# One input load regrouped in a pairwise-product kernel: all of B in the head, pairs 1 to 7 behind it

## Chip, cores and metric

One Trainium2 chip, all 8 cores, the same program on each with its own 64 rows of the batch. The metric is the device time of the slowest core in microseconds (us). The kernel before takes 59.18 us, the median of 3 runs (59.01 to 59.34).

## What is computed

```python
# A, B: (512, 32, 64) float32, W: (32, 64, 64) float32
proj = jnp.einsum('bfe,fde->bfd', A, W)              # one 64x64 product per field f
p = proj[:, :, None, :] * B[:, None, :, :]           # every projected field times every field of B
return p.reshape(512, 32 * 32, 64)
```

The output is 512 x 1024 x 64 float32 numbers: 16.78 MB on each core, against 1.57 MB of input.

## The kernel before

A core works on 64 rows of the batch. The 32 fields are taken as 16 pairs. On the 128 partitions lie, for the products, 64 rows times the two halves of B (16 fields each), and for the projection the two fields of a pair, 64 elements each.

**Inputs.** `inputs_sb` holds one wide line per partition: pair 0 of A and W (`AW`, 128 floats), then B (`G * E`, 1024 floats), then pairs 1 to 15 of A and W (128 floats each). Three DMAs, issued one behind the other on SyncE's queue (L78 to L80), fill it in this order: `head` (pair 0 and the first half of B, 320 KB), `middle` (the second half of B and pairs 1 to 3, 448 KB), `far` (pairs 4 to 15, 768 KB). Each has a semaphore of its own.

**Projection (TensorE).** `GROUPS` splits the pairs in four groups: pair 0, pairs 1 to 3, pairs 4 to 7, pairs 8 to 15, each with PSUM banks of its own and one step of `proj_ready`. Groups 0 and 1 are computed by `quadrants`: four 64x64 products for one pair, two of them to fill the upper half of the PSUM partitions. Groups 2 and 3 use `a_twice`, a copy in which every row block of A stands twice, so that one product fills both halves. GpSimd makes that copy in one instruction (L94) once `far` has landed. TensorE waits for `head`, then `middle`, then the copy (L116).

**Products (VectorE).** `multiply` (L135) is one TENSOR_TENSOR from PSUM and B into `products_sb`. The work is cut into 17 pieces: pair 0 with the first half of B's fields, pair 0 with the second half, then one piece of double size for each of pairs 1 to 15. VectorE waits for `head` and group 0 before piece 0, for `middle` before piece 1 (L143), and for `proj_ready` before the first piece of each group. All products have room of their own in SBUF; nothing is ever reused.

**Stores.** ScalarE waits for each piece and issues its store (L88): 2 of 512 KB, then 15 of 1024 KB. SyncE waits for all of them at the end.

Loads and stores run on the same 16 DMA engines of the core.

Of the kernel before, what the change touches and what calls it, by code (L numbers as in the profile page):

```python
# [9 lines left out]
P = 128  # L10
E = 64
# [4 lines left out]
G = 16  # L16
HEAD_G = 8
PAIRS = 16
ROWS = 64
# [1 line left out]


AW = ROWS + E
IN_HEAD = AW + HEAD_G * E
NEAR_PAIRS = 3
IN_MIDDLE = AW + G * E + NEAR_PAIRS * AW
IN_ALL = AW + G * E + (PAIRS - 1) * AW

# [6 lines left out]
DOUBLED = 4  # L35


def piece_spans():

    spans, at = [], 0  # L40
    for _, g0, g1 in PIECES:
        spans.append((at, at + 2 * (g1 - g0) * E))
        at = spans[-1][1]
    return spans


def projected_pairwise_products(nc, head, middle, far, out):
    SPANS = piece_spans()

    with ExitStack() as ctx:  # L50
        def sb(name, shape):
            return ctx.enter_context(nc.sbuf_tensor(name, shape, F32))

        def sem(name):
            return ctx.enter_context(nc.semaphore(name))

        inputs_sb = sb("inputs_sb", [P, IN_ALL])
        b_sb = inputs_sb[:, AW:AW + G * E]
        aw_sb = inputs_sb[:, AW + G * E:].rearrange("p (j c) -> p j c", c=AW)

        a_twice = sb("a_twice", [P, PAIRS - DOUBLED, 2, ROWS])
        products = sb("products_sb", [P, SPANS[-1][1]])

        ps_proj = ctx.enter_context(nc.psum_tensor("ps_proj", [P, len(GROUPS), 2, PSUM_BANK], F32))

        head_loaded = sem("head_loaded")
        middle_loaded = sem("middle_loaded")
        far_loaded = sem("far_loaded")
        a_doubled = sem("a_doubled")
        proj_ready = sem("proj_ready")  # L70
        products_ready = sem("products_ready")
        stored = sem("stored")

        block = ctx.enter_context(nc.Block())

        @block.sync
        def _(sp):
            sp.dma_start(inputs_sb[:, 0:IN_HEAD], head[:, :]).then_inc(head_loaded, 16)  # L78
            sp.dma_start(inputs_sb[:, IN_HEAD:IN_MIDDLE], middle[:, :]).then_inc(middle_loaded, 16)
            sp.dma_start(inputs_sb[:, IN_MIDDLE:], far[:, :]).then_inc(far_loaded, 16)  # L80
            sp.wait_ge(stored, 16 * len(PIECES))

        @block.scalar
        def _(act):
            for n, (a, z) in enumerate(SPANS):
                act.wait_ge(products_ready, n + 1)
                place = out[a * P:z * P].rearrange("(p c) -> p c", p=P)
                act.dma_start(place, products[:, a:z]).then_inc(stored, 16)  # L88

        @block.gpsimd  # L90
        def _(pool):
            pool.wait_ge(far_loaded, 16)
            once = aw_sb[:, DOUBLED - 1:, 0:ROWS].rearrange("p j (o r) -> p j o r", o=1)
            nc.gpsimd.tensor_copy(  # L94
                a_twice[:, :, :, :],
                once.to_broadcast([P, PAIRS - DOUBLED, 2, ROWS])).then_inc(a_doubled, 1)

        @block.tensor
        def _(pe):
            def quadrants(q, k, aw):  # L100

                for h in range(2):
                    rows = slice(h * E, (h + 1) * E)
                    for half in range(2):
                        last = nc.tensor.matmul(  # L105
                            ps_proj[half * ROWS:(half + 1) * ROWS, q, h, k * E:(k + 1) * E],
                            aw[rows, 0:ROWS], aw[rows, ROWS:AW], start=True, stop=True)
                return last

            pe.wait_ge(head_loaded, 16)  # L110
            quadrants(0, 0, inputs_sb[:, 0:AW]).then_inc(proj_ready, 1)
            pe.wait_ge(middle_loaded, 16)
            for k, j in enumerate(GROUPS[1]):
                last = quadrants(1, k, aw_sb[:, j - 1, :])
            last.then_inc(proj_ready, 1)
            pe.wait_ge(a_doubled, 1)  # L116
            for q in (2, 3):
                for k, j in enumerate(GROUPS[q]):
                    for h in range(2):
                        rows = slice(h * E, (h + 1) * E)  # L120
                        last = nc.tensor.matmul(  # L121
                            ps_proj[:, q, h, k * E:(k + 1) * E],
                            a_twice[rows, j - DOUBLED, :, :].rearrange("p o r -> p (o r)"),
                            aw_sb[rows, j - 1, ROWS:AW], start=True, stop=True)
                last.then_inc(proj_ready, 1)

        @block.vector
        def _(dve):
            def multiply(n, q, k):
                _, g0, g1 = PIECES[n]  # L130
                a, z = SPANS[n]
                shape = [P, 2, g1 - g0, E]
                proj = ps_proj[:, q, :, k * E:(k + 1) * E].rearrange("p h (o e) -> p h o e", o=1)
                b = b_sb[:, g0 * E:g1 * E].rearrange("p (o g e) -> p o g e", o=1, e=E)
                nc.vector.tensor_tensor(  # L135
                    products[:, a:z].rearrange("p (h g e) -> p h g e", h=2, e=E),
                    proj.to_broadcast(shape), b.to_broadcast(shape),
                    ALU.mult).then_inc(products_ready, 1)

            dve.wait_ge(head_loaded, 16)  # L140
            dve.wait_ge(proj_ready, 1)
            multiply(0, 0, 0)
            dve.wait_ge(middle_loaded, 16)  # L143
            multiply(1, 0, 0)
            for q in (1, 2, 3):
                dve.wait_ge(proj_ready, q + 1)
                for k, j in enumerate(GROUPS[q]):
                    multiply(j + 1, q, k)
# [39 lines left out]
```

## Time and profile before

| | us |
|---|---|
| median of 3 runs | 59.18 |
| the profiled execution's own time | 58.75 |
| its span, first to last instruction, slowest core (core 2) | 57.0 |
| spans of the other cores | 56.4 to 56.8 |
| VectorE busy | 35.4 |
| last product finished on core 2 (7.29 + 34.19) | 41.48 |
| TensorE busy | 6.8 |
| GpSimd busy | 1.7 |

The profiled execution's time is 1.75 us more than its span. How the views are read: a window row gives a stretch in us from the span's start, its length, the busy time and number of instructions of TensorE (PE), its weight load (PEld), VectorE (DVE) and GpSimd (POOL), then TensorE's granted clock as a share of full speed, the mean busy share of the core's 16 DMA engines, and the rate of what they moved. A share a little over 1 comes from packets counted with the stretch in which they began. A timeline row gives the start, the length from there to the last of a merged run of instructions, engine, line, operation, what it writes and reads, its count, and in brackets the idle time ahead of it and what ended that. ACTq and SPq are the sequencers that issue DMAs. The chain of waits goes back from the last work to what released it.

### The profile page before, as it was taken

To read this page: it belongs to the slowest core of one execution; us is meant where nothing else is said; L and a number is where in the kernel's file an instruction comes from. 1 tells how busy PE (TensorE), PEld (TensorE's weight loads), DVE (VectorE), ACT (ScalarE), POOL (GpSimd) and SP (SyncE) were. 2 spreads that over 40 slices of the span, in tenths; PEclk is the share of its full clock that TensorE was granted. 3 is DMA by queue.
4 is the path that set the end of the run, shared out by engine and by line. 5 is a ranking of instruction groups with operands and counts; after the bars stand their busy time and mean duration, and the time that the engine had idled before them with its cause. 6 is when DMAs were issued, how large, how long until landed. Compare 5 with 4: busy or idle time off the path is not lost.

```text
span 57.0 us, 227 instructions; the slowest of 8 cores (56.4 to 57.0 us)
## 1 busy us (share of the span) xinstructions
PE 6.8 (12%) x80; PEld 6.2 (11%) x80; DVE 35.4 (62%) x17; POOL 1.7 (3%) x5
## 2 busy tenths in 40 slices
PE   0030060089980000000000000000000000000000
PEld 0020050089970000000000000000000000000000
DVE  0008089999999999999999999999910000000000
POOL 1000000900000000000000000000000000000000
DMA  0789988599999999999999999999999999999970
GB/s 0 215 254 225 243 312 335 233 385 437 403 357 334 362 380 334 374 351 357 339 345 345 368 357 362 368 339 351 362 322 374 368 351 368 345 339 345 362 276 6
DMA packets 2880, 18.35 MB, mean 322 GB/s; under 512 B 320, under 2 KB 320, under 8 KB 960
## 3 DMA queue, kind: packets, MB, share of 16 engines
q10 hardware_dynamic: 2448, 16.78, 82.3%
q1 hardware_dynamic: 432, 1.57, 10.3%
HBM read 1.57 MB, written 16.78 MB: 322 GB/s over the span
## 4 chain that ended last, share of the span: by engine, by line
DVE 56%; DMA 11%; DVEq 4%; SPq 1%; issue 0%
DVE products_sb L135 56%; DMA inputs_sb<-middle 11%; DVEq L50 4%; SPq L78 1%
## 5 line engine op out<-in xcount | busy, mean ns | idle before, releaser
L135 DVE TENSOR_TENSOR products_sb<-ps_proj,inputs_sb 128x2048 f32<-128x2048 f32 (+1 forms) x17 | 35.4, 2157 | 6.1 <-PE ps_proj L105 4.3
L121 PE MATMUL ps_proj<-inputs_sb,a_twice 64*128 64x64 f32 x48 | 5.4, 419 | 3.3 <-POOL a_twice L94 3.3
L121 PEld LDWEIGHTS ps_proj<-inputs_sb,a_twice 64*128 64x128 f32 x48 | 5.2, 328 | 3.5 <-POOL a_twice L94 3.5
L105 PE MATMUL ps_proj<-inputs_sb 64*64 64x64 f32 x32 | 1.4, 325 | 6.8 <-DMA inputs_sb<-head 3.7
L105 PEld LDWEIGHTS ps_proj<-inputs_sb 64*64 64x64 f32 x32 | 1.0, 213 | 7.0 <-DMA inputs_sb<-head 3.7
L94 POOL COPY a_twice<-inputs_sb 128x1536 f32<-128x1536 f32 x1 | 1.5, 1462 | 9.6 <-DMA inputs_sb<-far 9.6
L160 POOL MEMSET const-float32-0.0<- 128x1 f32 x1 | 0.1, 98 | 0.2 <-issue 0.2
L160 POOL MEMSET const-bfloat16-1.0<- 128x1 bf16 x1 | 0.1, 101 | 0.0
L160 POOL MEMSET const-uint8-127<- 128x1 uint8 x1 | 0.1, 101 | 0.0
L160 POOL MEMSET const-float32-1.0<- 128x1 f32 x1 | 0.1, 98 | 0.0
## 6 DMA issues: line engine op xcount, KB each, us to landing
products<-products_sb ACTq DMA_DIRECT2D x15, 1024.0 KB, 9.9
products<-products_sb ACTq DMA_DIRECT2D x2, 512.0 KB, 4.8
inputs_sb<-far SPq DMA_DIRECT2D x1, 768.0 KB, 8.4
inputs_sb<-middle SPq DMA_DIRECT2D x1, 448.0 KB, 6.1
inputs_sb<-head SPq DMA_DIRECT2D x1, 320.0 KB, 2.9
```

The source lines that it names most:

```text
L50: with ExitStack() as ctx:
L78: sp.dma_start(inputs_sb[:, 0:IN_HEAD], head[:, :]).then_inc(head_loaded, 16)
L94: nc.gpsimd.tensor_copy(a_twice[:, :, :, :], once.to_broadcast([P, PAIRS - DOUBLED, 2, ROWS])).then_inc(a_doubled, 1)
L105: last = nc.tensor.matmul(ps_proj[half * ROWS:(half + 1) * ROWS, q, h, k * E:(k + 1) * E], aw[rows, 0:ROWS], aw[rows, ROWS:AW], start=True ...
L121: last = nc.tensor.matmul(ps_proj[:, q, h, k * E:(k + 1) * E], a_twice[rows, j - DOUBLED, :, :].rearrange("p o r -> p (o r)"), aw_sb[rows, ...
L135: nc.vector.tensor_tensor(products[:, a:z].rearrange("p (h g e) -> p h g e", h=2, e=E), proj.to_broadcast(shape), b.to_broadcast(shape), A ...
L160: nc = bacc.Bacc("TRN2", target_bir_lowering=False, num_devices=CORES)
```

## The change

`head` becomes pair 0 and all of B (576 KB), `middle` becomes pairs 1 to 7 (448 KB as before), `far` pairs 8 to 15 (512 KB). The doubling copy is cut in two: pairs 4 to 7 after `middle`, pairs 8 to 15 after `far`, each with its own step of `a_doubled`; TensorE waits for the first ahead of group 2 and for the second ahead of group 3. VectorE no longer waits for `middle` ahead of piece 1, as all of B has come with `head`. The three loads are still issued one behind the other. Sizes of groups, pieces and stores stay.

```diff
-IN_HEAD = AW + HEAD_G * E
-NEAR_PAIRS = 3
+IN_HEAD = AW + G * E
+NEAR_PAIRS = 7
@@ gpsimd
+            def double(j0, j1):
+                once = aw_sb[:, j0 - 1:j1 - 1, 0:ROWS].rearrange("p j (o r) -> p j o r", o=1)
+                return nc.gpsimd.tensor_copy(
+                    a_twice[:, j0 - DOUBLED:j1 - DOUBLED, :, :],
+                    once.to_broadcast([P, j1 - j0, 2, ROWS]))
+
+            pool.wait_ge(middle_loaded, 16)
+            double(DOUBLED, 1 + NEAR_PAIRS).then_inc(a_doubled, 1)
             pool.wait_ge(far_loaded, 16)
-            once = aw_sb[:, DOUBLED - 1:, 0:ROWS].rearrange("p j (o r) -> p j o r", o=1)
-            nc.gpsimd.tensor_copy(
-                a_twice[:, :, :, :],
-                once.to_broadcast([P, PAIRS - DOUBLED, 2, ROWS])).then_inc(a_doubled, 1)
+            double(1 + NEAR_PAIRS, PAIRS).then_inc(a_doubled, 1)
@@ tensor
-            pe.wait_ge(a_doubled, 1)
             for q in (2, 3):
+                pe.wait_ge(a_doubled, q - 1)
@@ vector
             multiply(0, 0, 0)
-            dve.wait_ge(middle_loaded, 16)
             multiply(1, 0, 0)
```

## Rows read from the trace of the kernel before

**Rows 1.** The page: busy times, DMA share and rate in 40 slices, DMA queues

```profile
PE 6.8 (12%) x80; PEld 6.2 (11%) x80; DVE 35.4 (62%) x17; POOL 1.7 (3%) x5
DMA  0789988599999999999999999999999999999970
q10 hardware_dynamic: 2448, 16.78, 82.3%
```

**Rows 2.** Windows of core 2: opening, gap, steady stream, end

```profile
core 2: us, PE busy (x) PEld busy (x) DVE busy (x) POOL busy (x), PEclk, DMA share, GB/s
1.50:2.00 0.50, 0.00 (x0) 0.00 (x0) 0.00 (x0) 0.00 (x0) 1.00 0.45 97
2.00:3.50 1.50, 0.00 (x0) 0.00 (x0) 0.00 (x0) 0.00 (x0) 1.00 0.88 253
3.50:7.00 3.50, 0.49 (x8) 0.31 (x8) 1.23 (x1) 0.00 (x0) 1.00 0.98 249
7.00:9.00 2.00, 0.92 (x24) 0.73 (x24) 1.71 (x2) 0.00 (x0) 1.00 0.88 320
9.00:10.50 1.50, 0.00 (x0) 0.00 (x0) 1.50 (x1) 0.47 (x1) 1.00 0.88 359
10.50:11.50 1.00, 0.00 (x0) 0.00 (x0) 1.00 (x2) 1.00 (x1) 1.00 0.30 119
11.50:14.50 3.00, 2.95 (x28) 2.95 (x30) 3.00 (x2) 0.00 (x0) 1.00 1.01 418
14.50:54.50 40.00, 2.44 (x24) 2.25 (x22) 26.98 (x13) 0.00 (x0) 1.00 1.01 356
```

**Rows 3.** Timeline of core 2, whole span, merged runs of instructions

```profile
1.63 0.43 SPq L80 DMA_DIRECT2D inputs_sb<-far  x1
3.69 0.49 PE L105 MATMUL ps_proj<-inputs_sb 64*64 64x64 f32 x8 [3.69 <-DMA inputs_sb<-head]
4.33 1.23 DVE L135 TENSOR_TENSOR products_sb<-ps_proj,inputs_sb 128x1024 f32<-128x1024 f32 x1 [4.33 <-PE ps_proj L105]
5.59 36.26 ACTq L88 DMA_DIRECT2D products<-products_sb  x17
7.29 34.19 DVE L135 TENSOR_TENSOR products_sb<-ps_proj,inputs_sb 128x1024 f32<-128x1024 f32 x16 [1.73 <-DMA inputs_sb<-middle]
7.31 0.92 PE L105 MATMUL ps_proj<-inputs_sb 64*64 64x64 f32 x24 [3.12 <-DMA inputs_sb<-middle]
10.03 1.46 POOL L94 COPY a_twice<-inputs_sb 128x1536 f32<-128x1536 f32 x1 [9.59 <-DMA inputs_sb<-far]
11.55 5.38 PE L121 MATMUL ps_proj<-inputs_sb,a_twice 64*128 64x64 f32 x48 [3.32 <-POOL a_twice L94]
```

**Rows 4.** Timeline of VectorE on core 2, from 12 to 20 us

```profile
10.63 11.07 DVE L135 TENSOR_TENSOR products_sb<-ps_proj,inputs_sb 128x2048 f32<-128x2048 f32 x5
```

**Rows 5.** The page: DMA issues, KB each, median us from issue to landing

```profile
inputs_sb<-far SPq DMA_DIRECT2D x1, 768.0 KB, 8.4
inputs_sb<-middle SPq DMA_DIRECT2D x1, 448.0 KB, 6.1
inputs_sb<-head SPq DMA_DIRECT2D x1, 320.0 KB, 2.9
```

**Rows 6.** The chain of waits on core 2, in order of time

```profile
1.16 6.10 DMA inputs_sb<-middle
```

**Rows 7.** Second start of VectorE on cores 1 (chain of waits) and 7 (timeline)

```profile
6.12 12.21 DVE products_sb L135 x6
...
4.90 1.23 DVE L135 TENSOR_TENSOR products_sb<-ps_proj,inputs_sb 128x1024 f32<-128x1024 f32 x1 [4.90 <-PE ps_proj L105]
6.48 34.19 DVE L135 TENSOR_TENSOR products_sb<-ps_proj,inputs_sb 128x1024 f32<-128x1024 f32 x16 [0.35 <-DMA inputs_sb<-middle]
```

**Rows 8.** Spans and granted clock of cores 1, 2 and 7

```profile
core 1: 56.5 us, clock 1.000
core 2: 57.0 us, clock 1.000
core 7: 56.4 us, clock 1.000
```

## Prediction

> **What bounds the kernel now.** I read the page first. VectorE is busy for 35.4 us of 57.0 and the DMA row stands at nines from the ninth slice to the last but one; the store queue alone takes 82.3% of the 16 engines' span for 16.78 MB [rows 1]. Then the timeline: VectorE's last piece ends at 7.29 + 34.19 = 41.48 us on core 2 [rows 3], yet the engines move 356 GB/s at a share of 1.01 until 54.5 us [rows 2]. So for its last 13 us the core does nothing but drain stores. The chain of waits is of help for its opening only: it names the middle load [rows 6], then VectorE, though VectorE makes a pair's 1,048,576 bytes every 2.20 us (five pieces in 11.07 us, the last one 2.28 long: (11.07 - 2.28) / 4) [rows 4], and at 356 GB/s the engines need 2.95 us for them. From the first large store on, the engines are never short of work again.
>
> The end is therefore: the moment from which the DMA engines are fed without a gap, and then a fixed amount of bytes. The only time to win or lose lies before it. The windows of core 2 show it: loads alone at about 250 GB/s to 7.0 us, loads and small stores together at 320 to 359 GB/s to 10.5 us, then a hole with a share of 0.30 from 10.5 to 11.5 us, and the stream after that [rows 2]. The hole is there because the two small stores (pieces 0 and 1) are through and piece 2, the first of a pair, is finished only at about 10.7 us. What a change does to the start of piece 2 it does to the end.
>
> **Removed and added work at no cost.** The bytes are the same in all (1,572,864 in, 16.78 MB out), so are the three load issues, the 17 products and the 17 stores. One GpSimd copy of 1.46 us [rows 3] becomes two; by element counts 1.46 x 512/1536 = 0.49 and 1.46 x 1024/1536 = 0.97 us, plus one more wait. Nothing is queued behind the first wait on GpSimd but the second copy. Groups 2 and 3 of TensorE begin at 11.55 us and take 5.38 us for 48 records; group 2 is a third of them, 1.8 us, done at 13.3 [rows 3]. VectorE asks for it three pairs after the start of piece 2 (8.43 us, below), at 8.43 + 3 x 2.20 = 15.0 us. That is 1.7 us of slack now; after the change the first copy starts with the middle load and group 2 is done some 2 us after it, so the slack grows. It was covered and stays covered: the price is zero on both sides, and the earlier copy gains nothing. If the cover were gone, it would be the far load that VectorE waits for, and this now carries only group 3, which is wanted four pairs (8.8 us) later still.
>
> **The head load.** It grows by 512 floats on 128 partitions, 262,144 bytes. The trace has no load of 576 KB. While loads run alone the engines move 253 GB/s (2.0 to 3.5 us) and 249 GB/s (3.5 to 7.0 us), at shares of 0.88 and 0.98 [rows 2]: 262,144 / 250 GB/s = 1.05 us. The bounds: 0.63 us at the fastest rate that any window shows, 418 GB/s, and 2.1 us if the load lands in proportion to its bytes from its issue (2.9 us for 320 KB [rows 5], 5.2 for 576, so +2.3, less a start-up of about 0.2). I take 1.05, since those rows are the same kind of transfer at the same time. TensorE starts at 3.69 + 1.05 = 4.74, VectorE's piece 0 at 4.33 + 1.05 = 5.38 us instead of 4.33. Piece 1 follows without a wait. By the later merged run (1.23 + 15 x 2.20 = 34.2) a small piece holds VectorE for about 1.14 us before the next can start, so VectorE is free at 5.38 + 2 x 1.14 = 7.66 us.
>
> The Trainium skill, page "DMA: Bandwidth & Descriptors", section on the anatomy of one DMA, fits a DMA's time as about 2.0 us plus the bytes at 436 GB/s, which would make the head 262,144 / 436e9 = 0.60 us later (an estimate from that page). The head's 2.9 us for 320 KB agree with this fit (2.75), but its slope is not what the windows show while eight cores load together.
>
> **The middle load.** It keeps its 448 KB, but they are now all pairs, and its last byte is number 1,048,576 of the load stream instead of 786,432: again 262,144 more bytes in front. At 250 GB/s it lands 1.05 us later: 7.26 [rows 6] becomes 8.31 us. From below the shift could be near zero, if what ends the load is a straggler and not its bytes: 786,432 bytes at 250 GB/s are through 3.15 us after the first byte at about 1.7 us, that is at 4.9, and the load lands 2.4 us later than that, because the far load, issued at 1.63 us [rows 3], shares the engines. From above, if it goes on in proportion: (7.26 - 1.7) x 1/3 = 1.85 us. I take 1.05, by the same two rows; no store can disturb it before about 7.9 us.
>
> **The wait that takes the place of the one removed.** Now piece 1 waits for the middle load for 1.73 us [rows 3], and while VectorE works on piece 1, TensorE computes group 1 (24 records, 0.92 us from 7.31) beside it. So piece 2 starts at 7.29 + 1.14 = 8.43 us, and group 1 costs nothing. After the change piece 1 is long done when the middle load lands (7.66 against 8.31), and group 1 lies bare: TensorE starts at 7.31 + 1.05 = 8.36, takes 0.92 and hands over in 0.15 (3.69 + 0.49 = 4.18, VectorE starts at 4.33 [rows 3]). Piece 2 starts at 9.43 us instead of 8.43. In short: 1.05 + 1.07 - 1.14 = +0.98. Behind the removed wait stands nothing that gains by it, except two small stores.
>
> **What the DMA engines make of that.** Today 7.0 to 10.5 us runs at a share of 0.88, so 0.12 x 3.5 = 0.42 us of the engines' time is empty there, and 0.70 us in the hole [rows 2]. After the change the two small stores come 1.14 us apart and fill the engines once the loads are through: I count a third of the 0.42 as won back, 0.15 us. The hole then lasts from about 10.5 us to the first data of piece 2 at 9.43 + 2.28 + 0.75 = 12.5 us (0.75 us from the end of a piece to data: 10.71 to about 11.5). Net: 0.98 - 0.15 = +0.83, taken as +0.8 us.
>
> **Sum.** Profiled execution 58.75 + 0.8 = 59.55 us, its span 57.0 + 0.8 = 57.8. The execution lay 0.43 below the median of the three; against that median the change gives 59.18 + 0.8 = 60.0 us.
>
> **Rivals.**
> *The delay is partly made up (59.5 us, 0.22).* VectorE starts its second run at 6.12 us on core 1, 6.48 on core 7 and 7.29 on core 2 [rows 3, 7], but their spans are 56.5, 56.4 and 57.0 [rows 8]: 1.17 us earlier is worth 0.5. If the steady 356 GB/s is a limit that idle time ahead of it relieves (the engines do 418 GB/s from 11.5 to 14.5 us [rows 2]), only some 0.3 of 0.8 us stays: 59.18 + 0.3 = 59.5; with loads that grow by 0.6 rather than 1.05 us, the same (0.6 + 1.07 - 1.14 = 0.5, less 0.15): 59.5. Against it: cores that share a limit even out among themselves, which doesn't help when all eight are late alike.
>
> The page "HBM Reference", section on specifications, in the Trainium skill gives each core of a pair about 358 GB/s; the trace agrees, with 356 GB/s in the steady stretch, and it shows 418 GB/s ahead of it, which that share alone would not let through.
>
> *Not slower (59.0 us, 0.12).* The middle load lands when it lands: core 7 gets its head 0.57 us after core 2 (VectorE at 4.90 and 4.33) but its middle 0.81 earlier (6.48 against 7.29) [rows 3, 7], so the landing hangs on a straggling engine and hardly on the bytes ahead. With a landing still at 7.26, group 1 is ready at 7.31 + 1.07 = 8.38, after VectorE is free (7.66), so piece 2 starts 0.05 earlier than today, and the earlier small stores fill 0.15 of the engines' empty time: -0.2, 59.0 us. It decides at a landing within 0.2 us of today's 7.26. Against it: the engines were 0.98 busy before 7 us, so more bytes ahead must push something.
>
> *Later still (60.7 us, 0.12).* Landings grow in proportion: 1.85 + 1.07 - 1.14 = 1.8 us, less 0.3 of better filled engines, +1.5. For it speaks that both loads land well behind their share of bytes today.
>
> That the change does not do what it says can hardly be: the loads are cut by two constants.
>
> **Chances and range.** The forecast, +0.5 to +1.2 us, has 0.54, its rivals 0.22, 0.12 and 0.12. A measurement of this kernel can tell about 0.5%, 0.3 us, from no change. Slower by more: 0.54 + 0.12 and half of 0.22, about 0.77; same: the other half and most of the not-slower case, 0.18; faster: 0.05, which needs a middle load that lands early. The range 59.1 to 60.7 takes in the made-up case and the upper bound up to its middle, and leaves out about 0.16.
>
> **What would show it.** In the profile after: VectorE's first start near 5.4 us and its two small pieces back to back (the head term); the middle load's landing near 8.3 and TensorE's 24 records from there (the middle term); an idle time of VectorE of 1.5 us or more ahead of piece 2, released by TensorE's L105 rather than by a DMA (the new wait); a hole of the DMA share near 10.5 to 12.4 us; no wait of VectorE for groups 2 and 3; the stream's rate unchanged near 356 GB/s. I would be wrong if the head comes much less than a microsecond later, if piece 2 starts before 8.7 us, or if the drain is faster after a longer hole.

## The result, and the profile after

The changed kernel takes 59.87 us (median of 6 runs, 59.56 to 60.13) against 59.21 us for the kernel before, timed beside it (6 runs, 59.01 to 59.34). That is 0.66 us slower by the medians, a ratio of 1.011; the ratio on record is 1.0132, 95% interval 1.0102 to 1.0163. The forecast was 60.0 in a range of 59.1 to 60.7. The time came out as forecast; the way to it did not, as the trace shows at once.

The spans of the profiled execution (60.13 us), to be read against [rows 8]:

```profile
core: us from the first to the last instruction, mean granted TensorE clock
core 0: 56.8 us, clock 1.000
core 1: 58.1 us, clock 1.000
core 2: 58.3 us, clock 1.000
core 3: 56.4 us, clock 1.000
core 4: 56.5 us, clock 1.000
core 5: 57.6 us, clock 1.000
core 6: 56.0 us, clock 1.000
core 7: 57.9 us, clock 1.000
```

Before, all eight lay between 56.4 and 57.0. Now, in every pair of neighbours (0 and 1, 2 and 3, 4 and 5, 6 and 7), one core is as fast as before or faster and the other 1.1 to 1.9 us behind it. Which of the two is late changes from run to run. Below, the late core is the one of a pair whose head lands later.

The timeline of core 2, the slowest, after the change (answers to [rows 3]):

```profile
6.97 0.49 PE L110 MATMUL ps_proj<-inputs_sb 64*64 64x64 f32 x8 [6.97 <-DMA inputs_sb<-head]
7.61 35.32 DVE L140 TENSOR_TENSOR products_sb<-ps_proj,inputs_sb 128x1024 f32<-128x1024 f32 x17 [7.61 <-PE ps_proj L110]
8.46 0.92 PE L110 MATMUL ps_proj<-inputs_sb 64*64 64x64 f32 x24 [0.99 <-DMA inputs_sb<-middle]
8.87 34.44 ACTq L88 DMA_DIRECT2D products<-products_sb  x17
9.71 1.04 POOL L94 COPY a_twice<-inputs_sb 128x1024 f32<-128x1024 f32 x1 [0.63 <-DMA inputs_sb<-far]
```

And of core 3, its neighbour:

```profile
5.23 0.49 PE L110 MATMUL ps_proj<-inputs_sb 64*64 64x64 f32 x8 [5.23 <-DMA inputs_sb<-head]
5.87 35.32 DVE L140 TENSOR_TENSOR products_sb<-ps_proj,inputs_sb 128x1024 f32<-128x1024 f32 x17 [5.87 <-PE ps_proj L110]
6.46 0.92 PE L110 MATMUL ps_proj<-inputs_sb 64*64 64x64 f32 x24 [0.73 <-DMA inputs_sb<-middle]
8.71 1.04 POOL L94 COPY a_twice<-inputs_sb 128x1024 f32<-128x1024 f32 x1 [1.64 <-DMA inputs_sb<-far]
```

Two things are to be seen. On core 2 VectorE starts at 7.61 us instead of 4.33, three times the delay that I had forecast. And it runs all 17 pieces in one row on both cores: the wait for group 1, which was to take the place of the wait removed, doesn't exist there. On core 2 piece 2 starts 2.26 us after the first (35.32 against 33.06 us for the 15 large pieces alone), at 9.87 us. Group 1 is ready at about 9.53 us (8.46 + 0.92 + 0.15), while VectorE is still at the small pieces. Of the eight cores, core 0 alone, one of the four early ones, shows a wait of some size for group 1, 0.71 us:

```profile
8.49 33.06 DVE L140 TENSOR_TENSOR products_sb<-ps_proj,inputs_sb 128x2048 f32<-128x2048 f32 x15 [0.71 <-PE ps_proj L110]
```

The late core is behind from its first bytes on. Both cores issue the head at 0.74 us of their own span, but this is what core 2 (first line) and core 3 (second line) do from 1.5 to 2.0 us, columns as in [rows 2]:

```profile
1.50:2.00 0.50, 0.00 (x0) 0.00 (x0) 0.00 (x0) 0.00 (x0) 1.00 0.00 0
1.50:2.00 0.50, 0.00 (x0) 0.00 (x0) 0.00 (x0) 0.00 (x0) 1.00 0.89 138
```

The late cores 1, 2, 5 and 7 have a DMA share of 0.00 there, the early ones 0.61 to 0.89. Over the six profiles with the grown head, the late core has 0.00 in 23 of 24 pairs (the exception is core 7 of the head grown alone) and the early one 0.55 or more. In the kernel before, too, the core with the smaller share in this stretch gets its head later in each pair (0.02 against 0.45, and TensorE at 4.34 against 3.69 us, on cores 3 and 2). Times are counted from each core's own first instruction, and the views don't tell how the zeros of two neighbours lie to each other.

The windows of core 2 (answers to [rows 2]; columns as there):

```profile
2.00:3.50 1.50, 0.00 (x0) 0.00 (x0) 0.00 (x0) 0.00 (x0) 1.00 0.86 206
3.50:7.00 3.50, 0.03 (x4) 0.03 (x4) 0.00 (x0) 0.00 (x0) 1.00 0.97 210
7.00:9.00 2.00, 1.01 (x28) 0.82 (x32) 1.39 (x2) 0.53 (x1) 1.00 0.70 261
9.00:10.50 1.50, 1.50 (x28) 1.38 (x20) 1.50 (x2) 0.87 (x2) 1.00 0.54 218
10.50:11.50 1.00, 1.00 (x13) 1.00 (x12) 1.00 (x1) 0.25 (x1) 1.00 0.99 397
11.50:12.50 1.00, 1.00 (x12) 1.00 (x14) 1.00 (x2) 0.00 (x0) 1.00 0.83 332
12.50:15.50 3.00, 2.19 (x22) 2.00 (x20) 3.00 (x2) 0.00 (x0) 1.00 0.85 350
15.50:54.50 39.00, 0.00 (x0) 0.00 (x0) 27.43 (x13) 0.00 (x0) 1.00 1.02 354
```

The loads run at 206 to 210 GB/s instead of 249 to 253, then the engines stand three to five tenths empty until 10.5 us, as the first store is issued only after piece 0, at 8.87 us. The stream is what it was, 354 GB/s (354 before as well from 15.5 to 54.5 us). In the first 12.5 us core 2 moves 210 GB/s x 12.5 us = 2.62 MB, against 241 x 12.5 = 3.01 MB before:

```profile
0.00:12.50 12.50, 4.53 (x62) 4.23 (x64) 4.89 (x4) 1.86 (x6) 1.00 0.70 210
```

(before, the same window)

```profile
0.00:12.50 12.50, 2.36 (x42) 1.99 (x42) 6.44 (x4) 1.67 (x5) 1.00 0.75 241
```

The 0.39 MB missing are 1.1 us at 354 GB/s; the span grew by 1.3.

### The profile page after: what moved, and what is told of

The parts are those of the page before. It is cut to its first block, busy times and chain, and to the rows that moved or that the text cites. A ratio compares the mean times of both kernels' runs of the same rounds, so it can differ in the third digit from the quotient of the medians.

```text
span 58.3 us, 228 instructions; the slowest of 8 cores (56.0 to 58.3 us)
## 1 busy us (share of the span) xinstructions
PE 6.7 (12%) x80; PEld 6.2 (11%) x80; DVE 35.3 (61%) x17; POOL 1.9 (3%) x6
## 4 chain that ended last, share of the span: by engine, by line
DVE 57%; DMA 11%; DVEq 4%; PE 1%; issue 0%
DVE products_sb L140 57%; DMA inputs_sb<-head 11%; DVEq L50 4%; PE ps_proj L110 1%; DVEq L146 0%
## 5 line engine op out<-in xcount | busy, mean ns | idle before, releaser
L94 POOL COPY a_twice<-inputs_sb 128x512 f32<-128x512 f32 (+1 forms) x2 | 1.7, 826 | 8.7 <-DMA inputs_sb<-middle 8.0
```

The costliest lines, as they stand in the source:

```text
L94: return nc.gpsimd.tensor_copy(a_twice[:, j0 - DOUBLED:j1 - DOUBLED, :, :], once.to_broadcast([P, j1 - j0, 2, ROWS]))
```

## The experiments

They fall into three groups, each on a chip of its own and timed against the kernel before on that chip; only ratios are compared across groups. Two theories were set down after the result and before these runs. Theory M is the prediction's: bytes ahead of the middle load, then group 1 laid bare. Theory H: the grown head lands very late on one core of each pair, and nothing else decides there.

### The head grown alone

```diff
-IN_HEAD = AW + HEAD_G * E
+IN_HEAD = AW + G * E
             multiply(0, 0, 0)
-            dve.wait_ge(middle_loaded, 16)
             multiply(1, 0, 0)
```

> Only the head grows (all of B), the middle load is pairs 1 to 3 alone (192 KB), the far load and the single doubling copy stay as before. The last byte that group 1 needs is number 786,432 of the loads, as before. Theory M (the prediction's: bytes ahead of the middle load, then group 1 laid bare): the middle load lands near 7.3 us as before, group 1 is ready at 8.4, piece 2 starts where it did, 59.0 to 59.3 us. Theory H (the grown head itself lands late, near 7 us, on one core of each neighbouring pair, and VectorE has all its three pieces behind it): first start of VectorE near 7.5 us on those cores, 59.8 to 60.0 us.

Measured: ratio 1.0126 (1.0074 to 1.0178). Cores 2 and 3 of it, first start of VectorE and the middle load's release of TensorE:

```profile
6.83 35.33 DVE L135 TENSOR_TENSOR products_sb<-ps_proj,inputs_sb 128x1024 f32<-128x1024 f32 x17 [6.83 <-PE ps_proj L105]
7.14 0.92 PE L105 MATMUL ps_proj<-inputs_sb 64*64 64x64 f32 x24 [0.45 <-DMA inputs_sb<-middle]
```

```profile
5.36 35.32 DVE L135 TENSOR_TENSOR products_sb<-ps_proj,inputs_sb 128x1024 f32<-128x1024 f32 x17 [5.36 <-PE ps_proj L105]
5.65 0.92 PE L105 MATMUL ps_proj<-inputs_sb 64*64 64x64 f32 x24 [0.43 <-DMA inputs_sb<-middle]
```

The middle load releases TensorE no later than in the kernel before on core 2 (7.14 against 7.31 us), as theory M's byte count says, though on core 7 it does (7.91 against 6.50). VectorE waits for it on no core, and yet the whole loss is there. The growth of the head is the loss by itself; what the change does to the middle load, the far load and the copies adds nothing that can be measured (the intervals, 1.0074 to 1.0178 and 1.0102 to 1.0163, would hide some 0.3 us).

### A short group 1

```diff
-GROUPS = (range(0, 1), range(1, 4), range(4, 8), range(8, 16))
+GROUPS = (range(0, 1), range(1, 2), range(2, 4), range(4, 8), range(8, 16))
+BANKS = (0, 1, 2, 0, 3)
...
+            for q in (1, 2):
+                for k, j in enumerate(GROUPS[q]):
+                    last = quadrants(q, k, aw_sb[:, j - 1, :])
+                last.then_inc(proj_ready, 1)
+            pe.wait_ge(products_ready, 2)
```

(on the changed kernel; pairs 4 to 7 take over group 0's banks once pieces 0 and 1 are done)

> The changed kernel, with pair 1 as a projection group of its own, so that VectorE can start piece 2 after 8 records of TensorE instead of 24 (about 0.46 us after the middle load instead of 1.07). Theory M: the bare 1.07 us shrinks by 0.6, 59.3 us. Theory H: the slowest cores don't wait for group 1 at all, 59.8 to 60.0 us, no change from the changed kernel.

Measured: 1.0125 (1.0094 to 1.0156), no change from the changed kernel that can be told; theory M's 59.3 us would have been a ratio of about 1.002. On its slowest core VectorE starts at 7.71 us and runs through:

```profile
7.71 35.32 DVE L143 TENSOR_TENSOR products_sb<-ps_proj,inputs_sb 128x1024 f32<-128x1024 f32 x17 [7.71 <-PE ps_proj L111]
```

Theory M's second term is off the path of the slowest cores.

### Only the head in flight

```diff
+            sp.wait_ge(head_loaded, 16)
             sp.dma_start(inputs_sb[:, IN_HEAD:IN_MIDDLE], middle[:, :]).then_inc(middle_loaded, 16)
```

(on the changed kernel)

> The changed kernel, with SyncE waiting for the head load before it issues the middle load. If the late heads come from the other loads sharing the engines (H with that cause), the head lands near 4.8 us on all eight cores, VectorE starts near 5.5 us everywhere, and the middle load, issued then, lands near 8.5 to 9 us: 59.7 to 60.2 us with even cores. If the late heads come from something else (a late start, the neighbouring core), heads stay near 7 us on half the cores, the middle load lands after 10 us there, and the time is 61 us or more.

Measured: 1.0438 (1.0404 to 1.0472). Both expectations were half right: the heads did land early everywhere, and the time is still over 61 us, as the middle load, issued only then, lets piece 2 start at 8.4 to 11.8 us. Cores 0 and 1:

```profile
5.05 0.49 PE L111 MATMUL ps_proj<-inputs_sb 64*64 64x64 f32 x8 [5.05 <-DMA inputs_sb<-head]
10.81 0.92 PE L111 MATMUL ps_proj<-inputs_sb 64*64 64x64 f32 x24 [5.27 <-DMA inputs_sb<-middle]
```

```profile
4.29 0.49 PE L111 MATMUL ps_proj<-inputs_sb 64*64 64x64 f32 x8 [4.29 <-DMA inputs_sb<-head]
7.42 0.92 PE L111 MATMUL ps_proj<-inputs_sb 64*64 64x64 f32 x24 [2.64 <-DMA inputs_sb<-middle]
```

With nothing behind it the head releases TensorE at 4.3 to 5.1 us on all eight cores, 4.88 on average against 3.92 in the kernel before. That is 0.96 us, about the 1.05 that I had taken, though the 320 KB of the kernel before had two more loads in flight behind them, so it is no clean price of the bytes. What takes the head of the late cores from 5 to 6.2 us and later are the other loads in flight. The late cores begin late here as well (share 0.00 from 1.5 to 2.0 us on core 0, 0.73 on core 1), so a late beginning is a part of the split that the other loads don't make. And now the middle load shows the same split, 7.42 against 10.81 us. The core whose head lands 0.76 us sooner issues its next loads sooner, and its neighbour's middle load comes 3.4 us later. That the neighbour's loads do this is read from the split within each pair; no kernel here let one core of a pair load alone, so neither this nor the reason for the late beginning is shown.

### All cores late alike

```diff
-            multiply(0, 0, 0)
             dve.wait_ge(middle_loaded, 16)
+            multiply(0, 0, 0)
             multiply(1, 0, 0)
```

(on the kernel before)

> The kernel before, with VectorE waiting for the middle load ahead of piece 0 as well: all eight cores start piece 2 one small piece later (1.13 us), at the same rate afterwards. If a later start of the stream goes to the end in full: 59.2 + 1.1 = 60.3 us. If it is partly made up, at 0.4 us for each us as between the cores of the kernel before: 59.6 us.

Measured: 1.0173 (1.0139 to 1.0207), 1.0 us (0.8 to 1.2) of a delay of 1.13: it goes to the end nearly in full. The chain from "piece 2 starts late" to "the end is late" holds for a delay that all cores share, and the rival in which such a delay is mostly made up falls. The run holds back the small stores too (piece 0 starts at 5.8 to 7.3 us instead of 4.1 to 5.0), so it does not part the start of piece 2 from the bytes stored before it.

### The far load held back

On the changed kernel, and on the kernel before (there behind the head, then behind the middle load):

```diff
+            sp.wait_ge(head_loaded, 16)
             sp.dma_start(inputs_sb[:, IN_MIDDLE:], far[:, :]).then_inc(far_loaded, 16)
```

> The changed kernel, with SyncE waiting for the head load before it issues the far load only; head and middle stay in flight together. If the head's stragglers come from the sheer number of bytes in flight behind it (all three loads), the late cores' first start of VectorE falls from 7.6 us to about 6 us and the time to about 59.3 on a chip where the kernel before takes 59.2 (ratio about 1.000 to 1.004). If the middle load alone is enough to hold the head up, the first starts stay at 6.9 us and later and the ratio at 1.010 to 1.013.

Measured: 1.016 (1.0123 to 1.0197). First starts of VectorE on the late cores 6.6 to 7.3 us, early 5.6 to 6.0: the split is smaller (1.0 to 1.4 us), but the time no better. With head and middle alone in flight the head is still held up.

> The kernel before, with SyncE waiting for the head load before it issues the far load. The far load is wanted by VectorE only at about 15 us and lands at 10 us, so it can wait. If bytes in flight hold the middle load up, it lands near 6 us on all cores instead of 6.1 to 7.3, VectorE's second run starts 0.5 to 0.9 us sooner on the slowest core, and the ratio is 0.985 to 0.992. If the neighbouring core's traffic sets the middle load's landing anyway, the ratio is 0.997 to 1.003.

Measured: 1.0164 (1.0109 to 1.0219), the largest miss. The middle load does land sooner, VectorE's piece 1 starts sooner (6.3 us at the latest over the cores, against 7.29), and the kernel is slower. Cores 1 and 0 (in this order), windows from 3.5 us:

```profile
3.50:7.00 3.50, 1.39 (x32) 1.03 (x32) 2.15 (x2) 0.00 (x0) 1.00 0.97 164
7.00:10.50 3.50, 0.01 (x3) 0.00 (x0) 3.50 (x3) 0.30 (x1) 1.00 0.80 301
```

```profile
3.50:7.00 3.50, 1.41 (x32) 1.04 (x32) 2.83 (x3) 0.00 (x0) 1.00 0.76 220
7.00:10.50 3.50, 0.00 (x0) 0.00 (x0) 3.50 (x2) 1.15 (x1) 1.00 1.02 414
```

Core 1 moves 164 GB/s at a share of 0.97 while its neighbour has the lead, and ends at 57.5 us against 56.3. So "piece 2 early" is not enough, and engines can be busy and slow. That the few bytes of the late core make the loss fits these rows, but is not tested.

> The kernel before, with SyncE waiting for the middle load before it issues the far load. The middle load has the core's engines to itself: if its own far load is what delays it, it lands near 5.5 us everywhere and the ratio falls below 0.99, unless the far load, issued near 6 us among the stores, lands after about 13 us and makes VectorE wait for group 2 (needed at 15 us less 1.5 for the copy and 1.8 for the projection). If neighbours matter more, ratio 0.997 to 1.003.

Measured: 1.0431 (1.037 to 1.0491). The far load releases GpSimd at 11.1 to 13.3 us, and VectorE waits for group 2, on core 6 for 2.69 us, as the first expectation had it:

```profile
13.33 1.46 POOL L95 COPY a_twice<-inputs_sb 128x1536 f32<-128x1536 f32 x1 [12.88 <-DMA inputs_sb<-far]
16.86 26.47 DVE L136 TENSOR_TENSOR products_sb<-ps_proj,inputs_sb 128x2048 f32<-128x2048 f32 x12 [2.69 <-PE ps_proj L122]
```

### The head cut again

```diff
+IN_B = AW + G * E
+            sp.dma_start(inputs_sb[:, IN_HEAD:IN_B], rest_b[:, :]).then_inc(b_loaded, 16)
...
+            dve.wait_ge(b_loaded, 16)
             multiply(1, 0, 0)
```

(on the changed kernel, IN_HEAD as before; four loads)

> The changed kernel, with the head load cut again at half of B: pair 0 and half of B (320 KB), the other half of B (256 KB, its own semaphore, VectorE waits for it ahead of piece 1), pairs 1 to 7, pairs 8 to 15, all issued one behind the other. Theory H: piece 0 starts at 4.3 to 5.0 us on all cores as in the kernel before, the second half of B lands at about 5 us on the early and 7 us on the late cores, so piece 1 is done one piece sooner than in the changed kernel and piece 2 waits for group 1 on the late cores (ready at about 9.5 us); piece 2 starts 0.4 us sooner than the 9.87 us of the changed kernel, ratio 1.005 to 1.008. Theory M: the middle load lands where it does in the changed kernel on all cores and sets the end, ratio 1.013.

Measured: 1.0201 (1.0154 to 1.0248), worse than both theories had it. VectorE starts at 4.1 to 5.2 us on all cores, and the two small pieces run on. But then core 4:

```profile
7.95 0.92 PE L113 MATMUL ps_proj<-inputs_sb 64*64 64x64 f32 x24 [3.47 <-DMA inputs_sb<-middle]
8.94 33.06 DVE L143 TENSOR_TENSOR products_sb<-ps_proj,inputs_sb 128x2048 f32<-128x2048 f32 x15 [1.96 <-PE ps_proj L113]
```

and the windows ahead of its first large store:

```profile
7.00:10.50 3.50, 2.55 (x40) 2.44 (x42) 1.56 (x1) 1.65 (x2) 1.00 0.95 382
10.50:12.50 2.00, 2.00 (x24) 2.00 (x22) 2.00 (x2) 0.00 (x0) 1.00 0.34 141
```

This comes near the opening that I had predicted for the real one: middle load near 8 us, group 1 bare, 1.96 us idle ahead of piece 2 (forecast 1.77), the hole at 10.5 to 12.5 us, and an idle time ahead of piece 2 on all eight cores (0.9 to 2.9 us). The bare group 1 is there once the head is on time. Its price here, 2.0%, is more than the forecast's 0.8 us; a fourth load is in flight.

> The kernel with the head cut again (run e7_split_head), with pair 1 as a projection group of its own. There the bare group 1 does stand ahead of piece 2 on all cores. Theory M's second term says: 0.6 us off, ratio 1.020 falls to about 1.010. If the end follows the bytes moved early and not the start of piece 2, less: the hole before piece 2's store (share 0.15 to 0.65 from 10.5 to 12.5 us) shrinks by 0.6 us, which is the same bytes, so this theory also wants 1.010. No gain would speak against both.

(the same with the short group 1 of above) Measured: 1.0154 (1.0124 to 1.0184). Piece 2 starts at 8.20 us on average over the cores instead of 8.80, the full 0.6 us sooner (core 4: 8.49 instead of 8.94). Of the time some 0.3 us of the expected 0.6 seem to be gained, but the two intervals overlap, so neither the gain nor its size is shown.

### The pair of kernels once more, and a candidate

> The kernel before once more, for its trace beside the others of this call: ratio 0.997 to 1.003. Slowest core: VectorE's first start at 4.3 to 5.0 us, second at 7.0 to 7.3, and about 3.0 MB moved by 12.5 us.

Measured: 1.0034 (0.9999 to 1.0069), spans 56.3 to 56.7 us in its profile. That is how well two like kernels can be told apart here.

> The changed kernel once more, beside the others: ratio 1.010 to 1.016. One core of each neighbouring pair starts VectorE at 6.2 to 7.6 us, the other at 5.1 to 5.9, if the late head is a property of the kernel and not of one execution.

Measured: 1.0155 (1.0108 to 1.0201). Cores 0 and 1:

```profile
6.66 2.36 DVE L140 TENSOR_TENSOR products_sb<-ps_proj,inputs_sb 128x1024 f32<-128x1024 f32 x2 [6.66 <-PE ps_proj L110]
9.31 33.06 DVE L140 TENSOR_TENSOR products_sb<-ps_proj,inputs_sb 128x2048 f32<-128x2048 f32 x15 [0.29 <-PE ps_proj L110]
```

```profile
5.19 35.32 DVE L140 TENSOR_TENSOR products_sb<-ps_proj,inputs_sb 128x1024 f32<-128x1024 f32 x17 [5.19 <-PE ps_proj L110]
```

Late and early cores again: VectorE first starts at 6.3 to 7.1 and 5.0 to 5.4 us; spans 57.0 to 57.6 and 55.3 to 56.1. On core 0, a late one, there is a bare group 1 of 0.29 us, a rest of the 1.77 that I had put there.

> The kernel before, its middle load cut in two (the second half of B, 256 KB; pairs 1 to 3, 192 KB), each with its own semaphore, all loads issued one behind the other, and pair 1 a projection group of its own. VectorE's piece 1 starts when the half of B lands (5.5 to 6.5 us instead of 6.1 to 7.3), piece 2 about 0.46 us after the pairs land (7.3 at the latest), near 7.8 instead of 8.43 us on the slowest core. If a landing depends on bytes ahead alone: ratio 0.989 to 0.995. If one more load in flight makes the late cores' loads straggle further: 1.000 to 1.010.

Measured: 1.0074 (1.0043 to 1.0105). VectorE runs through on five cores and piece 2 starts at 7.6 us at the latest, against 8.1 in the kernel before on this chip (6.97 + 1.13), and there is no gain. The ratio is a little above 1, but its interval overlaps that of the kernel before against itself (0.9999 to 1.0069), so a loss is not shown either. Core 4, one of its slowest, moves more by 12.5 us (263 GB/s against 258 in the kernel before on this chip) but less in the stream (350 against 354). Why an earlier start is not rewarded is open. No kernel here beat the one before.

How the loss is spread over the cores is best seen from the spans of all timed executions (means over executions; the difference is that within a pair, mean over the four pairs). Each group of runs stands under its own kernel before:

| kernel | ratio | slowest core | mean core | difference in a pair |
|---|---|---|---|---|
| before (first group) | 1 | 56.83 | 56.39 | 0.43 |
| head grown alone | 1.0126 | 57.58 | 56.54 | 1.18 |
| short group 1 | 1.0125 | 57.62 | 56.53 | 1.43 |
| only the head in flight | 1.0438 | 59.40 | 58.01 | 2.26 |
| all cores late alike | 1.0173 | 57.88 | 57.22 | 0.66 |
| before (second group) | 1 | 56.84 | 56.43 | 0.41 |
| changed kernel, far load behind the head | 1.0160 | 57.83 | 56.87 | 1.26 |
| before, far load behind the head | 1.0164 | 57.83 | 56.86 | 1.11 |
| before, far load behind the middle load | 1.0431 | 59.35 | 58.43 | 1.11 |
| head cut again | 1.0201 | 58.00 | 57.23 | 0.57 |
| before (third group) | 1 | 56.77 | 56.34 | 0.45 |
| before once more | 1.0034 | 57.00 | 56.42 | 0.49 |
| changed kernel | 1.0155 | 57.67 | 56.60 | 1.46 |
| head cut again, short group 1 | 1.0154 | 57.65 | 56.81 | 0.59 |
| before, middle load cut, short group 1 | 1.0074 | 57.13 | 56.74 | 0.30 |

With the grown head and all loads issued at once (head grown alone, short group 1, changed kernel) the mean core loses 0.14 to 0.26 us, the slowest 0.75 to 0.9: most of the loss is that two neighbours no longer end together. In the runs of the result itself the changed kernel has 58.08, 57.06 and 1.53; the one execution of the kernel before with spans beside it has 57.0 and 56.6, so there the mean core may have lost 0.4. With the head on time and all cores late (all cores late alike, head cut again) it is the mean that loses 0.8.

## Why the prediction was right, and where it was not

**What bounds the kernel: right, with a limit.** The stream runs at 354 GB/s as before, and a common delay of 1.13 us ahead of it cost 1.0 (all cores late alike). The rule "what a change does to the start of piece 2 it does to the end" fails core by core: on core 0 piece 2 moves from 7.83 (6.69 + 1.14) to 8.49 us and the span stays 56.8, and with the far load held back in the kernel before an earlier piece 2 goes with a later end. The small piece's 1.14 us is right (2.26 for two), but the sum given for it, 1.23 + 15 x 2.20, doesn't yield it.

**Cost at nothing: right.** Two copies of 0.61 and 1.04 us, no wait of VectorE for groups 2 and 3; the first copy was 0.12 over the 0.49 scaled by elements, the second 0.07 over the 0.97.

**The head load: the step that failed.** I took +1.05 us for all cores, from the mean rate of one core, with 2.1 as the upper end. On core 2 it was 7.61 - 4.33 = +3.28, on core 3 5.87 - 4.98 = +0.89 (4.98 from core 3's timeline before); over the eight cores VectorE's first start goes from 4.56 to 6.52 us on average, +1.96. The cores fall in two halves: +2.7 to +3.3 us on the late ones, +0.7 to +1.1 on the early ones. With three loads in flight the head of the late core is no longer far ahead of its middle load: TensorE starts on them at 6.97 and 8.46 us on core 2, 1.49 apart, against 3.62 before (3.69 and 7.31). A few tenths of a microsecond of the lateness are there at the first bytes (share 0.00 to 2.0 us); the rest is made by the other loads in flight, as the head alone in flight showed, and how far the neighbour's loads take part is open. The metric is the slowest core, so a term had to be asked for on the worse core of a pair, and [rows 3, 7] showed the sign of it: head and middle landings of cores 2 and 7 in opposite order. I used that for a rival that ends not slower; the same straggling worked the other way.

**The middle load: right where it was read, of little weight.** +1.05 forecast, 8.46 - 7.31 = +1.15 on core 2, +0.77 on average. On three of the four early cores it came sooner than before (6.46 against 7.24 on core 3).

**The wait for group 1: wrong on the slowest cores.** Forecast idle time ahead of piece 2: 1.77 us; core 2 shows none, core 0 0.71, and shortening the group gained nothing that can be told. With the head on time it appears as forecast (1.96 us, head cut again).

**The hole and the sum.** Forecast from 10.5 to 12.4 us; on core 2 it lies at 7 to 10.5 us instead (shares 0.70 and 0.54), around the issue of the first stores; on core 0 it does lie from 10.5 to 12.5 us (share 0.52). Piece 2 was forecast for 9.43 and started at 9.87. Averaged over the cores it starts 0.98 us later, the forecast's own figure, but single cores lie between 0.2 us sooner and 2.6 us later. That +0.8 us was forecast and +0.66 measured is thus luck and no confirmation of the terms: a head term three times too small on half the cores was offset by a group-1 term that isn't paid there.

**Rivals.** Made up in the stream: falls for a common delay, holds for an early core such as core 0. Not slower: falls. Later still: its price of +1.5 us was for landings in proportion to bytes; the head of the late core went beyond even that, but piece 2 follows the head there without the 1.07 us of group 1.

## What to carry to other kernels

When loads decide the opening of a kernel on all cores, price a landing per core and on the later of two neighbours, not by bytes over a mean rate; and look whether the spans of neighbours end together, since a change can leave the mean core alone and cost a per cent on the slowest. Look twice at bytes added to the load that gates the first work, as they stand ahead of every store: here 256 KB more in it were the whole loss. A small first load is not enough by itself, though: with the head cut again the kernel was no faster, as the next pairs came too late. A forecast that meets the time still needs its terms looked up in the trace: here the run that grew the head alone, and the one that shortened group 1, showed what the total hid.

## What the runs showed of the hardware

Two neighbouring cores don't get through the opening evenly. With the same program and the same bytes, TensorE starts on their heads at 4.29 and 5.05 us and on their next loads at 7.42 and 10.81 (only the head in flight); in the changed kernel the gap of the first load is 1.1 to 2.1 us (6.97 against 5.23 on cores 2 and 3), in the kernel before, with 320 KB, at most 0.65 us. A load of 576 KB took 6.2 us from issue to landing on core 2 of the changed kernel, against 2.9 for 320 KB [rows 5]. The page "DMA: Bandwidth & Descriptors" of the Trainium skill, section on the anatomy of one DMA, has a fit of 2.0 us plus the bytes at 436 GB/s, measured on DMAs that GpSimd issues, while these are issued by SyncE; the estimate by it is 3.35 us. From issue to TensorE's start it took 3.55 us on core 1 (4.29 - 0.74), the earliest core with the head alone in flight, and 4.31 on its neighbour.

Busy engines can be slow ones: core 1 moved 164 GB/s at a share of 0.97 from 3.5 to 7.0 us (kernel before with the far load behind the head). In the steady stretch from 14.5 to 54.5 us every core of every kernel comes to 347 to 361 GB/s. This agrees with the share of about 358 GB/s that "HBM Reference" of the Trainium skill, section on specifications, gives each of two streaming cores; the 401 to 445 GB/s seen on many cores between 9 and 12.5 us, on both cores of a pair (438 on cores 0 and 1, each from 10.5 to 12.5 us, kernel before with the far load behind the head), are above it.
